# Layer 1 of a four-layer graph stack: VectorE and ScalarE in another order, ten Abs as one difference and one Abs

## The diff under test

The Abs of (number + unrow) is split: GpSimd adds the two for all ten tiles in one operation, into a buffer of two slots, one graph ahead; ScalarE takes one Abs over 128x1280, then the Relu as before. On ScalarE the copy of the upper half of the scores (step 0 of eight) moves from behind the slopes to the head of the step, the exponential (step 5 of eight) from ahead of these Abs to behind the normalising of x, and the squares (one step in four) from behind the Abs to the end of the step. On VectorE the softmax pieces of steps 0 to 5 move ahead of the two bends.

```diff
--- before.py
+++ after.py
@@ -577,7 +577,8 @@
         s.slots = 4
         s.SJ = sb("SJ", [P, 4, ECAP], F32R)
         s.SIT = sb("SIT", [P, 3, TILES, P])
-        gap = sb("gap", [P, TILES, P], BF16)
+        gap = sb("gap", [P, 2, TILES, P], BF16)
+        far = sb("far", [P, TILES, P], BF16)
         unrow = sb("unrow", [P, TILES, B])
         SJl = sb("SJl", [P, 2, ECAP])
         s.xT = sb("xT", [P, P])
@@ -610,6 +611,7 @@
         s.c_mm = sem("c_mm")
         s.sj_ok = sem("sj_ok")
         gap_ok = sem("gap_ok")
+        far_ok = sem("far_ok")
         sit_ok = sem("sit_ok")
         ends_in = sem("ends_in")
         rows_ok = sem("rows_ok")
@@ -762,8 +764,18 @@
                 pool.memset(put_b[:, :, :].bitcast(F32), 0.0).then_inc(pad_ok, 1)
                 pool.wait_ge(pad_ok, 2)
                 q = Steps(pool, seq_g)
-                for n in range(B):
+                for n in range(B + LAG - 1):
                     b = n % 2
+                    j = n - LAG + 1
+                    if j >= 0:
+                        if j == 0:
+                            pool.wait_ge(unrow_ok, 2)
+                        if j >= 2:
+                            pool.wait_ge(far_ok, j - 1)
+                        pool.tensor_tensor(gap[:, j % 2, :, :], e.number1[:, 0:P].unsqueeze(1).broadcast_to([P, TILES, P]),
+                                           unrow[:, :, j:j + 1].broadcast_to([P, TILES, P]), ALU.add).then_inc(gap_ok, 1)
+                    if n >= B:
+                        continue
                     pool.wait_ge(s.hi_ok, 2 * n + 2)
                     pool.wait_ge(s.lo_ok, n + 1)
                     if n >= R:
@@ -923,6 +935,11 @@
                         act.copy(aT[:, TILES // 2 * half:TILES // 2 * (half + 1), :],
                                  bank[:, 0:TILES // 2 * H].rearrange("p (j c) -> p j c", c=H)).then_inc(at_ok, 1)
 
+                    if soft(n, 0):
+                        act.wait_ge(e_mm, 3 * n)
+                        if inner or n > R:
+                            act.wait_ge(at_mm, 2 * K - 2)
+                        act.copy(top[:, :], bE[H:2 * H, 0:ECAP]).then_inc(low_ok, 1)
                     if O:
                         act.wait_ge(o_mm, o + 1)
                         if o % Q == 0 and o >= 2 * Q:
@@ -932,11 +949,6 @@
                         slope(0)
                     if A:
                         slope(1)
-                    if soft(n, 0):
-                        act.wait_ge(e_mm, 3 * n)
-                        if inner or n > R:
-                            act.wait_ge(at_mm, 2 * K - 2)
-                        act.copy(top[:, :], bE[H:2 * H, 0:ECAP]).then_inc(low_ok, 1)
                     if soft(n, 6):
                         keep_exponentials(ring[2], 0)
                         keep_exponentials(ring[0], 1)
@@ -946,19 +958,11 @@
                         if inner or m >= 2:
                             act.wait_ge(o_mm, m - 1)
                         act.copy(wt[:, mb, :, P:W], aT[:, :, HEADS * r:HEADS * (r + 1)]).then_inc(wa_ok, 1)
-                    if soft(n, 5):
-                        act.wait_ge(z_ok, K)
-                        act.activation(top[:, :], top[:, :], ACT.Exp).then_inc(ex_ok, 1)
                     if weighted(n + 1, inner):
-                        if m == -1:
-                            act.wait_ge(unrow_ok, 2)
-                        else:
+                        act.wait_ge(gap_ok, m + 2)
+                        if m >= 0:
                             act.wait_ge(sit_ok, m + 1)
-                        for j in range(TILES):
-                            act.activation(gap[:, j, :], e.number1[:, 0:P], ACT.Abs,
-                                           bias=unrow[:, j, m + 1:m + 2]).then_inc(gap_ok, 1)
-                    if spread(n):
-                        squares(act, e, s, fours(n) - 1, range(Q))
+                        act.activation(far[:, :, :], gap[:, (m + 1) % 2, :, :], ACT.Abs).then_inc(far_ok, 1)
                     if N:
                         act.wait_ge(s.xT_mm, g + 1)
                         act.copy(s.xT[:, :], pair_bank(pos, 1)[:, 0:P]).then_inc(s.xT_ok, 1)
@@ -977,13 +981,18 @@
                         act.copy(grs[:, (pos + 1) % 2, :], pair_bank(pos, 1)[:, P:2 * P]).then_inc(s.hi_ok, 1)
                     if N2:
                         normalise_x(act, e, s, K, pos + 2)
+                    if soft(n, 5):
+                        act.wait_ge(z_ok, K)
+                        act.activation(top[:, :], top[:, :], ACT.Exp).then_inc(ex_ok, 1)
                     if weighted(n + 1, inner):
-                        act.wait_ge(gap_ok, TILES * (m + 2))
+                        act.wait_ge(far_ok, m + 2)
                         if m + 1 >= 3:
                             act.wait_ge(o_mm, m - 1)
                             act.wait_ge(sit_out[(m + 1) % 3], 16 * ((m + 1) // 3))
-                        act.activation(s.SIT[:, (m + 1) % 3, :, :], gap[:, :, :], ACT.Relu, bias=e.ones[:, 0:1],
+                        act.activation(s.SIT[:, (m + 1) % 3, :, :], far[:, :, :], ACT.Relu, bias=e.ones[:, 0:1],
                                        scale=-1.0).then_inc(sit_ok, 1)
+                    if spread(n):
+                        squares(act, e, s, fours(n) - 1, range(Q))
 
                 every_step(act, step, LAG + 6)
 
@@ -1016,19 +1025,6 @@
 
                     if N2:
                         number_rows(v, e, s, K, pos + 2, inner or n >= 0)
-                    if A:
-                        bend(0)
-                        bend(1)
-                    if n == 4:
-                        v.wait_ge(ends_in, 16)
-                        v.tensor_tensor_scan(top[:, :], e.ones[0:H, 0:1].broadcast_to([H, ECAP]), es[:, :], 0.0,
-                                             ALU.mult, ALU.add).then_inc(rows_ok, 1)
-                    if n == 6:
-                        for k, bank in enumerate((ring[2], ring[0])):
-                            v.wait_ge(rows_mm, k + 1)
-                            v.tensor_scalar(unrow[:, TILES // 2 * k:TILES // 2 * (k + 1), :],
-                                            bank[:, 0:TILES // 2 * B].rearrange("p (j g) -> p j g", g=B), 1.0 / MARK, 1.0,
-                                            ALU.mult, ALU.subtract).then_inc(unrow_ok, 1)
                     if soft(n, 0):
                         v.wait_ge(low_ok, K)
                         v.tensor_tensor(es[:, :], bE[0:H, 0:ECAP], top[:, :], ALU.add).then_inc(es_ok, 1)
@@ -1056,6 +1052,19 @@
                         z.n = 4
                         z.wait()
                         v.tensor_tensor(top[:, :], es[0:H, :], top[:, :], ALU.subtract).then_inc(z_ok, 1)
+                    if A:
+                        bend(0)
+                        bend(1)
+                    if n == 4:
+                        v.wait_ge(ends_in, 16)
+                        v.tensor_tensor_scan(top[:, :], e.ones[0:H, 0:1].broadcast_to([H, ECAP]), es[:, :], 0.0,
+                                             ALU.mult, ALU.add).then_inc(rows_ok, 1)
+                    if n == 6:
+                        for k, bank in enumerate((ring[2], ring[0])):
+                            v.wait_ge(rows_mm, k + 1)
+                            v.tensor_scalar(unrow[:, TILES // 2 * k:TILES // 2 * (k + 1), :],
+                                            bank[:, 0:TILES // 2 * B].rearrange("p (j g) -> p j g", g=B), 1.0 / MARK, 1.0,
+                                            ALU.mult, ALU.subtract).then_inc(unrow_ok, 1)
                     if S:
                         v.wait_ge(at_ok, 2 * eights(m))
                         if inner or m >= 2:
```

## The program it belongs to

```python
def _L1_gnn_ref(h, adj_mat, W_l, W_r, w_attn):       # H, F = 8, 16
    g_l = (h @ W_l.T).reshape(b, n, H, F)
    g_r = (h @ W_r.T).reshape(b, n, H, F)
    g_sum = g_r[:, :, None, :, :] + g_l[:, None, :, :, :]
    e = jnp.einsum('bijhf,f->bijh', jax.nn.leaky_relu(g_sum, SLOPE), w_attn)
    e = jnp.where(adj_mat[..., None] == 0, -jnp.inf, e * adj_mat[..., None])
    a = jax.nn.softmax(e, axis=2)
    attn_res = jnp.einsum('bijh,bjhf->bihf', a, g_r)
    return jax.nn.leaky_relu(attn_res.reshape(b, n, H * F), SLOPE)
...
x = _layernorm(x + _L0_gnn_ref(x, adj, ...))
x = _layernorm(x + _L1_gnn_ref(x, adj, ...))
x = _layernorm(x + _L2_gnn_ref(x, adj, ...))
x = _layernorm(x + _L3_gnn_ref(x, adj, ...))
```

## The kernel as it stood

| what | value |
|---|---|
| device time, median of 3 runs | 1464.04 us (1462.37 to 1465.86) |
| profiled execution, its own time and its span | 1466.29 us, 1464.6 us |
| busy TensorE / VectorE / ScalarE / GpSimd | 87% / 76% / 75% / 20% of the span |
| b_gap, line 958 (ScalarE) | 640 operations, 194.0 us busy, first start 252.8 us, last 905.8 us |
| one copy b_os per step (line 930) | 64, first at 273.4 us, last at 912.8 us |
| c_bb in layer 2, line 1218 (GpSimd TENSOR_SCALAR, 128x128) | 808 ns each |
| granted TensorE clock, whole span | 0.955 of full speed |

### One profiled run, no edit

The page is one execution under the profiler, slowest core; times in us unless marked ns, Lnnn a source line. Parts: engine busy times, 40 slices in busy tenths (PEclk is TensorE's granted clock), DMA queues, the critical chain, the costliest instruction groups (busy, mean ns, idle before and its releaser), DMA issues. The chain is left out here.

```text
span 1464.6 us, 28685 instructions
## 1 busy us (share of the span) xinstructions
PE 1277.3 (87%) x9211; PEld 1097.0 (75%) x9270; DVE 1109.0 (76%) x2234; ACT 1101.3 (75%) x2988; POOL 295.2 (20%) x708
## 2 busy tenths in 40 slices
PE   7982777999889998889989877799999999999867
PEld 6872555777777777777777677688888888888767
DVE  4875767677776867868678565589998989898957
ACT  5762545777877778787777798688888888888746
POOL 2012333222222222222222100000010001001176
PEclk9995999899998999999999999899999999999979
DMA  5301546677776677877767675888788877777234
GB/s 138 95 23 28 220 173 229 238 266 258 260 263 237 244 250 265 279 248 252 259 233 271 229 250 209 323 305 276 268 272 278 282 268 274 276 271 271 91 104 128
DMA packets 132062, 333.23 MB, mean 228 GB/s; under 512 B 14980, under 2 KB 73988, under 8 KB 131908
## 3 DMA queue, kind: packets, MB, share of 16 engines
q1 hardware_dynamic: 131908, 331.33, 65.5%
HBM read 194.64 MB, written 136.64 MB: 226 GB/s over the span
## 5 line engine op out<-in xcount | busy, mean ns | idle before, releaser
L1004 DVE SCALAR_TENSOR_TENSOR b_rl<-duo,b_rh 128x512 fp32r<-128x512 f32 (+1 forms) x192 | 115.4, 601 | 150.8 <-ACT b_rh L915 150.7
L958 ACT ACTIVATE b_gap<-number,b_unrow 128x128 bf16<-128x128 f32 x640 | 194.0, 390 | 0.0
L890 PE MATMUL bank<-b_wt,b_SIT 128*128 128x136 f32 x1280 | 175.4, 296 | 17.1 <-DVE b_wt L1067 13.4
L890 PEld LDWEIGHTS bank<-b_wt,b_SIT 128*128 128x128 f32 x1280 | 164.9, 202 | 24.1 <-DVE b_wt L1067 15.8
L1247 PE MATMUL wide<-W2c,c_h 128*128 128x128 f32 x1280 | 173.9, 275 | 2.9
L1247 PEld LDWEIGHTS wide<-W2c,c_h 128*128 128x128 f32 x1280 | 170.1, 193 | 3.3
L915 ACT ACTIVATE b_rh<-duo 128x512 fp32r<-128x512 f32 (+1 forms) x192 | 101.0, 526 | 85.8 <-PE duo L532 85.8
L772 POOL CAST b_put_b<-b_hi 128x8 fp32r<-128x8 f32 x64 | 47.6, 743 | 493.1 <-ACT b_grs L977 405.2
L1377 DVE TENSOR_REDUCE c_var<-c_ysq 128x4 f32<-128x512 f32 (+1 forms) x192 | 113.5, 591 | 41.7 <-ACT c_ysq L1306 41.5
L1067 DVE TENSOR_TENSOR b_wt<-bank,b_aT 128x512 f32<-128x512 f32 (+1 forms) x192 | 103.0, 587 | 43.2 <-PE bank L851 43.2
L1218 POOL TENSOR_SCALAR c_bb<-bet,deg 128x128 f32<-128x128 f32 x64 | 50.6, 808 | 412.0 <-DVE c_res L1437 412.0
(11 more groups left out here) (246 smaller groups left out, 3219.4 us busy)
## 6 DMA issues: line engine op xcount, KB each, us to landing
si_d<-b_SI SPq DMA_DIRECT2D x64, 640.0 KB, 3.0
sj_d<-b_SJ SPq DMA_DIRECT2D x64, 640.0 KB, 4.3
b_SJl<-sj_d SPq DMA_DIRECT2D x64, 640.0 KB, 5.4
sit_d<-b_SIT SPq DMA_DIRECT2D x64, 640.0 KB, 5.9
c_SJ<-sj_d SPq DMA_DIRECT2D x64, 640.0 KB, 5.4
c_SI<-si_d SPq DMA_DIRECT2D x64, 640.0 KB, 6.7
c_SIT<-sit_d SPq DMA_DIRECT2D x64, 640.0 KB, 4.2
gr_d<-b_grp SPq DMA_DIRECT2D x64, 96.0 KB, 3.0
```

The source lines that it names most:

```text
L890: d = pe.matmul(ring[1][:, 0:W], s.SIT[:, m % 3, j, :], wt[:, mb, j, :], start=(j == 0), stop=(j == TILES - 1))
L958: act.activation(gap[:, j, :], e.number1[:, 0:P], ACT.Abs, bias=unrow[:, j, m + 1:m + 2]).then_inc(gap_ok, 1)
L1004: v.scalar_tensor_tensor(rl[:, b, 0:w], bU[b][:, 0:w], 0.0, rh[:, b, 0:w].bitcast(F32), ALU.max, ALU.subtract).then_inc(v_ok, 1)
```

## Measured

The edit saved 6.0% of the run time.

The changed kernel takes 1376.97 us (median of 4 runs, 1376.18 to 1377.48) against 1464.95 us before (again 4 runs): a ratio of 0.940, 95% interval 0.9384 to 0.9417, 88 us less.

A forecast was written before the change was run, and what follows sets the result against it. TensorE sets the pace while layer 1 packs and weights graphs together; 53.0 us of waits plus 13.6 us of slow steps make 66.6 us, three quarters counted, 50 us: 1414 us, range 1396 to 1436 us.

The forecast's parts named there:

- The three waits: TensorE's queue in layer 1, 250 to 840 us: waits for b_xT 19.8, b_wt 22.1, b_es 11.1 us, all removed, 53.0 us.
- the discount: Counts three quarters of 66.6 us, 50 us, because VectorE becomes the limit in steps with a scan and four graphs finished.
- the slow clock: TensorE's twenty matmuls after idling in the exponential's step, 4.81 against 2.55 us: six slow steps at 2.26 us, 13.6 us.
- the last 14 steps: Steps without new graphs, about 5.5 us each: no gain added for them.
- The strongest other side: GpSimd's difference takes 8.1 us a graph, nothing gained, last 14 steps stretch by 2.6 us: 1495 us; slower 0.03.

## Review

### Why the time fell by 88 us and not by 50

**The main cause is the order, not the ten Abs.** With both engines in the new order and all ten Abs left on ScalarE the kernel took 1385.7 us, 80 of the 88 us. With the Abs split and both orders left as they were it took 1457.6 us, 8.5 us less than before, although ScalarE lost 105 us of work in it. TensorE set the pace, and its queue waited for results that stood behind other work in VectorE's and ScalarE's program order.

**The three waits: named rightly.** The prediction took 53.0 us of TensorE's idle time, in waits for the copy b_xT, the product b_wt and the sum b_es, and said that the change takes each away. In the trace after, 2.1 us of them are left. With VectorE's order alone the wait for b_wt fell from 22.1 to 1.7 us, with ScalarE's alone the one for b_xT from 19.8 to 0.4. The one for b_es, 11.1 us, needed a move on each engine: it stayed in both of these runs, and went when only the copy and the sum were put first, which alone gave 19.5 us.

**The step that failed: the discount.** The prediction cut the sum of 66.6 us to three quarters, on the ground that VectorE becomes the limit in steps that hold a scan and finish four graphs. It doesn't: the step with the third scan, the finishing and the squares fell from 11.08 to 9.39 us, as short as the others. VectorE idles only 0.3 us in it; but in the step that finishes four graphs without a scan it idles 1.9 us, and that step takes 9.30. The softmax pieces (the scans, the sum b_es and the subtraction) went into time in which VectorE had idled ahead of the bends, its operations b_rl that wait for ScalarE's b_rh. Of the 150.8 us ahead of them in the kernel before, in the row below, 64.2 are left after the change:

```profile
L1004 DVE SCALAR_TENSOR_TENSOR b_rl<-duo,b_rh 128x512 fp32r<-128x512 f32 (+1 forms) x192 | 115.4, 601 | 150.8 <-ACT b_rh L915 150.7
```

The discount had no row behind it, while the idle time that could take the pieces stood on the page. Without it the forecast would have been 1397 us, still 20 us above what was measured; other terms were off too.

**Mis-sized: the slow clock.** The prediction counted 13.6 us, six times what one group of twenty matmuls lost. Summed over steps 12 to 61 (layer 1 runs one step per graph; length of each step times what its granted clock lacked of 1.00) it was 23.9 us before and 0.0 after: 17.1 us in the steps with the exponential and the ones behind them, 6.8 in two steps that hold the wait for b_es, which the prediction left out. In the stretch that it read, twenty matmuls took 4.81 us in place of 2.55, about what the lower level, 1.2 in place of 2.4 GHz, makes of them, after TensorE had waited 1.72 us for b_xT.

**Left out: what waits hide in busy time.** TensorE's idle time in these steps fell by 48.9 us, the slow clock gave 23.9, and of the 83.1 us by which they became shorter 10.3 are left over, by subtraction: time that records show as busy. One step shows how, before and then after: start, us, line.

```profile
483.93 0.28 PE L532 MATMUL duo<-b_SI,b_lo 128*128 128x256 f32 x1
...
484.91 0.86 PE L518 MATMUL bank<-b_SI,b_C 128*128 128x512 f32 x3 [0.70 <-DVE b_wt L1067]
```

```profile
446.18 0.28 PE L532 MATMUL duo<-b_SI,b_lo 128*128 128x256 f32 x1
446.30 0.75 PE L518 MATMUL bank<-b_SI,b_C 128*128 128x512 f32 x3
```

Unhindered, the next matmul starts 0.12 us after the last, while that one's record lasts 0.28 us. Before, it started 0.98 us after. The wait cost 0.86 us and is listed with 0.70. Counted this way for every matmul of these steps outside the slow stretches, from start to start against the shortest spacings of its kind, such hidden time fell by about 12 us, an estimate near the 10.3. The two spans differ by 89.7 us: 83.1 in steps 12 to 61, 4.1 behind them (the prediction had put the last 14 steps at nothing), 2.9 ahead of them, less 0.4 from layer 2 on. So of the 39.7 us by which 50 fell short, 16.6 are the discount, 10.3 the slow clock, 10.3 the hidden time and 7.0 the steps at both ends; against this the idle time fell by 48.9 us, 4.1 less than the 53.0, and layer 2 took the 0.4.

**The strongest other side did not come about.** It had the difference run at 8.1 us a graph, and its 1495 us was added up wrongly: 14 steps longer by 2.6 us add 36 us, which makes 1500. The difference takes 2.35 us. What can make GpSimd's part dear is something else, and the prediction did not have it: added to the kernel before, with a result that nobody reads, the same difference made it 32.7 us slower. VectorE's scans stand still while it runs, and TensorE's wait for b_wt, which stands behind the scans, grew by 21.7 us. That is why the split alone gave 8.5 us: against the kernel with the unused difference, the shorter Abs gave 41 us (1498.5 to 1457.6), and the blocked scans took most of it back. In the new order most scans have ended 0.9 us or more before the difference starts, and only two of 32 run beside it. The median of the backward ones is 1.75 us with it and 1.75 us with the ten Abs, for they now start beside another GpSimd operation, the 128x128 difference of 0.43 us, and end 1.34 us after that. The split adds its 8.7 us to the orders' 80. An order with the 128x1280 difference moved elsewhere was not tried.

### To carry to other kernels

When one engine's in-order queue is the limit, list the waits that end in it, and for each look at what stands ahead of the releasing instruction on its own engine; moving that into a time when its engine idles can be worth more than removing work from it. Add the slow clock behind the longest waits, over all steps and not one, and don't discount the sum for a new limit without a row that shows the step in which it would bind. Before giving work to GpSimd, look at what VectorE does at that moment.

### What the runs showed of the hardware

A VectorE scan with both inputs in SBUF and a GpSimd difference exclude each other. In the two runs that had the 128x1280 difference in the old order, 54 scans started while it ran: scans of 1.47 or 1.53 us took 2.13 to 3.63 us, and each ended 1.34 to 1.35 us after the difference. The other direction shows in five pairs of the changed kernel: with the scan started first, by about 0.01 us, GpSimd's 128x128 difference took 1.69 us in place of 0.43, and the scan no longer than alone. One pair, VectorE's row and GpSimd's:

```profile
362.44 1.48 DVE L1019 TENSOR_TENSOR_SCAN b_top<-b_mark,b_es 64x640 f32<-64x640 f32 x1
```

```profile
362.44 1.69 POOL L790 TENSOR_TENSOR b_grest<-b_grs,b_grp 128x128 f32<-128x128 f32 x1
```

The Trainium skill, page SBUF — State Buffer, section Who interferes with whom, says that a VectorE instruction with two SBUF inputs contends with a GpSimd instruction that reads SBUF, that the shared port pair is an exclusive lock, and that "Issue order, not op shape, decides who blocks."; the traces agree, with these numbers. Operations of VectorE that take one input from PSUM, such as b_rl, kept their 0.69 us beside the difference.
